# Ranks' products between two tiles of a down step, routing steps moved, norms of chunk 1 shared, last group's row additions moved

### What is the reference?

```python
xn = _layernorm(x, axis=-1)
# attention: one head of width 256, batches of 1024 tokens
q = einsum('bte,de->btd', xn, Wq) + bq;  k = ... Wk, bk;  v = ... Wv, bv
z = einsum('bqk,bkd->bqd', softmax(einsum('bqd,bkd->bqk', q, k) / sqrt(256)), v)
# ffn: 16 experts of hidden size 128, the best 2 of each token; a shared one of 512
gates = softmax(xn @ Wg.T);  scores, inds = top_k(gates, 2);  scores /= sum(scores)
y = sum over the 2 of scores * (silu(xn @ We_gate.T) * (xn @ We_up.T)) @ We_down.T
shared = silu(xn @ Ws_gate.T) * (xn @ Ws_up.T) @ Ws_down.T
y = y + sigmoid(xn @ Wsg.T) * shared
out = x + z + y
```

### Which lines change?

It splits a `down` step into its two tiles on TensorE and puts `ranks` between the two tiles of `down` (3, 1), where it had come behind `counts`, ahead of that `down`. `slots` 0 moves from ahead of the `hidden` and `shared_sum` parts of step 25 to behind them, `slots` 1 into step 27 behind its gated product, and `slot_parts` with it. The splits of experts 6, 8 and 9 move by one or by part of a step. The norms of chunk 1 are made by VectorE for two tiles and by ScalarE for two, where ScalarE had made four. The high and low parts of weights 3 come behind these norms. In the last group of attention all four `rows` steps stand behind the maxima, between the low parts of the probabilities, where two had stood between the scores and two at the end.

```diff
@@ -107,6 +107,10 @@
 
     def down(c, m, ahead, amid, behind):
         steps.append(("down", c, m))
+
+        if (c, m) == (3, 1):
+            steps.append(("ranks",))
+        steps.append(("down_second", c, m))
         steps.extend(ahead)
         if m == 1:
             hidden_held()
@@ -126,8 +130,8 @@
 
 
     beside = {
-        0: ([("router_split",), ("root", 1), ("stats", 2)], [("invert", 1), ("weights_lo", 3)], []),
-        1: ([("weights_hi", 3), ("norm", 1)], [("logits", 0), ("weights_lo", 4), ("weights_hi", 4)], []),
+        0: ([("router_split",), ("root", 1), ("stats", 2)], [("invert", 1)], []),
+        1: ([("norm", 1), ("weights_hi", 3), ("weights_lo", 3)], [("logits", 0), ("weights_lo", 4), ("weights_hi", 4)], []),
         2: ([], [("tokens_in", 1)], [("stats", 3)]),
         3: ([], [], [("stats", 4)]),
         4: ([("weights_lo", 5)],
@@ -154,14 +158,15 @@
         21: ([], [("logits_turn", 7)], [("best_experts", 3)]),
         22: ([], [("choices",), ("hot", 0)], []),
         23: ([("hot", 1)], [], []),
-        24: ([("counts",)], [], [("ranks",), ("expert_split", 5)]),
-        25: ([("slot_sums",), ("slots", 0), ("slots", 1)], [("expert_split", 6)], []),
-        26: ([], [("slot_parts",)], []),
-        27: ([], [], [("slot_hots", 0), ("slot_hots", 1), ("blocks", 0)]),
+        24: ([("counts",)], [], [("expert_split", 5)]),
+        25: ([("slot_sums",)], [], [("slots", 0)]),
+        26: ([], [("expert_split", 6)], []),
+        27: ([], [("slots", 1), ("slot_parts",)], [("slot_hots", 0), ("slot_hots", 1), ("blocks", 0)]),
         28: ([("expert_split", 7)], [], []),
         30: ([("slot_hots", 2)], [], []),
         31: ([("rows_map", 0), ("rows_map", 1)], [], []),
-        32: ([("expert_split", 8)], [("expert_split", 9)], []),
+        32: ([], [("expert_split", 8)], []),
+        33: ([], [("expert_split", 9)], []),
         34: ([], [("slot_hots", 3), ("slot_hots", 4)], []),
         35: ([("rows_map", 2)], [], []),
         36: ([("rows_map", 3), ("slot_hots", 5), ("rows_map", 4), ("slot_hots", 6)], [], []),
@@ -233,10 +238,12 @@
         steps += scores(g, 1)
         if g == 1:
             steps += probs(new - 1)
-        steps += [("scores_max", g, 1), *rows(new)]
+
+        late = g == GROUPS - 1
+        steps += [("scores_max", g, 1), *([] if late else rows(new))]
         if g:
             steps += weigh(old if g < GROUPS - 1 else old - 1)
-        steps += [*scores(g, 2), ("scores_max", g, 2), *rows(new + 1)]
+        steps += [*scores(g, 2), ("scores_max", g, 2), *([] if late else rows(new + 1))]
         steps += [*scores(g, 3), ("scores_max", g, 3)]
         if g in (1, 3):
             steps.append(("keys_load", g // 2 + 2))
@@ -256,9 +263,10 @@
         else:
             steps += [("probs", new - 1), *weigh(old), ("tops", g), ("probs_lo", new - 1), ("tops_max", g),
                       *weigh(old + 1), ("spread", g), ("less", new), ("less", new + 1), ("less", new + 2),
-                      *[("probs", new + t) for t in range(CT)], ("probs_lo", new), ("less", new + 3), *weigh(old + 2),
-                      ("probs_lo", new + 1), *weigh(old + 3), ("probs_lo", new + 2), ("probs_lo", new + 3),
-                      *rows(new + 2), *rows(new + 3), *sum((weigh(new + t) for t in range(CT)), [])]
+                      ("probs", new), ("probs", new + 1), ("probs", new + 2), ("probs_lo", new), ("less", new + 3),
+                      ("probs", new + 3), *rows(new), *weigh(old + 2), ("probs_lo", new + 1), *rows(new + 1),
+                      *weigh(old + 3), ("probs_lo", new + 2), *rows(new + 2), ("probs_lo", new + 3), *rows(new + 3),
+                      *sum((weigh(new + t) for t in range(CT)), [])]
     return steps
 
 
@@ -573,7 +581,7 @@
 
 
         def normed_away(c):
-            return 2 if c == 0 else 0
+            return 2 if c < 2 else 0
 
         def normed_before(c):
             return sum(CT - normed_away(k) for k in range(c + 1))
@@ -583,8 +591,8 @@
             return 6 if m == 0 else 4
 
         def norms_wait(e, c):
-            if c == 0:
-                e.wait_ge(normed_v, normed_away(0))
+            if normed_away(c):
+                e.wait_ge(normed_v, sum(normed_away(k) for k in range(c + 1)))
             e.wait_ge(normed_a, normed_before(c))
 
 
@@ -852,25 +860,25 @@
                             tokens, gate)
                     product(ps[:, bu, :], lambda p, k: shared_w[:, p, j * BANK + (KD + k) * P:j * BANK + (KD + k + 1) * P],
                             lambda q, k: xT_of(c)[:, q, k, :], up)
-                elif kind == "down":
-                    c, m = a
-                    b, prev = 6 + m, before[("down", c, m)][1]
-                    if (c, m) == (0, 0):
-                        e.wait_ge(shift_made, 2)
-                        e.wait_ge(shared_lo, 6)
-                    if prev is not None:
-                        e.wait_ge(shared_added, 2 * nth[prev])
-                    for n in (2 * m, 2 * m + 1):
-                        at, total = 0, SJ * len(PASSES)
-                        for j in range(SJ):
-                            if n == 0:
-                                e.wait_ge(hT_lo, SJ * c + j + 1)
-                            for p, q in PASSES:
-                                ins = e.matmul(ps[:, b, (n % 2) * D:(n % 2 + 1) * D], hT[:, p, j, n * P:(n + 1) * P],
-                                               shared_w[:, q, 2 * KD * SH + j * D:2 * KD * SH + (j + 1) * D],
-                                               start=(at == 0), stop=(at == total - 1))
-                                at += 1
-                        ins.then_inc(downed, 1)
+                elif kind in ("down", "down_second"):
+                    (c, m), b = a, 6 + a[1]
+                    n, at, total = 2 * m + (kind == "down_second"), 0, SJ * len(PASSES)
+                    if kind == "down":
+                        prev = before[("down", c, m)][1]
+                        if (c, m) == (0, 0):
+                            e.wait_ge(shift_made, 2)
+                            e.wait_ge(shared_lo, 6)
+                        if prev is not None:
+                            e.wait_ge(shared_added, 2 * nth[prev])
+                    for j in range(SJ):
+                        if n == 0:
+                            e.wait_ge(hT_lo, SJ * c + j + 1)
+                        for p, q in PASSES:
+                            ins = e.matmul(ps[:, b, (n % 2) * D:(n % 2 + 1) * D], hT[:, p, j, n * P:(n + 1) * P],
+                                           shared_w[:, q, 2 * KD * SH + j * D:2 * KD * SH + (j + 1) * D],
+                                           start=(at == 0), stop=(at == total - 1))
+                            at += 1
+                    ins.then_inc(downed, 1)
                 elif kind == "last_down":
 
                     (m, late), c = a, NCH - 1
@@ -1280,10 +1288,11 @@
                     e.wait_ge(inverted, 5 * n - 1)
                     e.scalar_tensor_tensor(out=negm[:, ts], in0=moments[:, ts, 0], scalar=-1.0, in1=rstd[:, ts],
                                            op0=ALU.mult, op1=ALU.mult).then_inc(inverted, 1)
-                elif kind == "norm" and a[0] == 0:
-                    e.wait_ge(inverted, inverse_of(0))
-                    for n in range(normed_away(0)):
-                        normed(e, 0, n, normed_v)
+                elif kind == "norm" and normed_away(a[0]):
+                    c = a[0]
+                    e.wait_ge(inverted, inverse_of(c))
+                    for n in range(normed_away(c)):
+                        normed(e, c, n, normed_v)
                 elif kind == "router_split":
                     e.wait_ge(router_hi, 1)
                     remainder(router[:, :, RLO:RLO + RC], router_f[:, :, :], router[:, :, 0:RC], router_lo)
```

### What did one profiled run look like?

The page is one execution under the profiler, slowest core; times in us unless marked ns, Lnnn a source line. Parts: engine busy times, 40 slices in busy tenths (PEclk is TensorE's granted clock), DMA queues, the critical chain, the costliest instruction groups (busy, mean ns, idle before and its releaser), DMA issues.

```text
span 522.8 us, 10090 instructions
## 1 busy us (share of the span) xinstructions
PE 514.4 (98%) x3492; PEld 470.5 (90%) x3493; DVE 403.6 (77%) x839; ACT 280.9 (54%) x467; POOL 173.8 (33%) x162
## 2 busy tenths in 40 slices
PE   8999999999999999999999999999999999999997
PEld 7798988878889999999999888989989898989897
DVE  5889457898887686767775378996987869697996
ACT  4777775246655464555554448273735536272652
POOL 0001021111005777777750432524060705133410
PEclk9999999999999999999999999999999999999999
DMA  8927275101113655886585710622062202112111
GB/s 310 398 103 276 87 294 221 61 31 47 46 60 112 195 181 182 245 292 192 177 151 149 251 41 15 219 66 86 21 206 77 82 30 71 52 39 82 42 51 61
DMA packets 29888, 69.29 MB, mean 133 GB/s; under 512 B 5008, under 2 KB 9488, under 8 KB 28816
## 3 DMA queue, kind: packets, MB, share of 16 engines
q1 hardware_dynamic: 22496, 49.68, 26.2%
q0 software_dynamic: 6912, 18.88, 13.6%
q10 hardware_dynamic: 432, 0.09, 0.1%
HBM read 41.37 MB, written 27.26 MB: 131 GB/s over the span
## 4 chain that ended last, share of the span: by engine, by line
PE 86%; DVE 6%; ACT 3%; issue 2%; DMA 1%; POOL 0%; SPq 0%; POOLq 0%; DVEq 0%
PE ps L732 52%; PE ps L939 11%; PE ps L738 8%; PE ps L869 7%; PE ps L971 6%; PE ps L824 1%; DVE probs_f L1570 1%; DMA stage_gu<-in_shared 1%; PE ps L833 1%; DVE acc L1346 1%; ACT probs_f L1240 1%; ACT xn L1075 1%; DMA blk_x<-rows,row 1%; PE ps L886 1%; POOL blk_x L699 0%
## 5 line engine op out<-in xcount | busy, mean ns | idle before, releaser
L719 POOL DMA_INDIRECT rows_y<-ytab,slot x64 | 75.9, 1186 | 135.9 <-DVE acc L1585 120.0
L699 POOL DMA_INDIRECT blk_x<-rows,row x80 | 83.5, 1044 | 58.9 <-DVE row L1450 31.5
L732 PE MATMUL ps<-vv,pT 128*128 128x258 f32 x768 | 97.6, 284 | 0.0
L732 PEld LDWEIGHTS ps<-vv,pT 128*128 128x128 f32 x768 | 95.1, 189 | 1.0
L732 PE MATMUL ps<-xT,shared_w 128*128 128x512 f32 x384 | 93.0, 394 | 1.6 <-DVE sil L1327 1.4
L732 PEld LDWEIGHTS ps<-xT,shared_w 128*128 128x128 f32 x384 | 70.7, 188 | 17.0 <-issue 2.2
L732 PE MATMUL ps<-qT,xbT_hi 128*128 128x512 f32 x256 | 79.5, 392 | 0.5 <-ACT scored_t L1055 0.3
L939 PE MATMUL ps<-expert_w,blk_xT 128*128 x480 | 66.6, 288 | 0.1
L939 PEld LDWEIGHTS ps<-expert_w,blk_xT 128*128 128x128 f32 x480 | 59.7, 190 | 0.5 <-issue 0.5
L732 PEld LDWEIGHTS ps<-qT,xbT_hi 128*128 128x128 f32 x256 | 46.9, 188 | 10.2 <-DVE vv L1250 0.6
L1240 ACT ACTIVATE probs_f<-probs_f 128x1024 f32<-128x1024 f32 x32 | 33.6, 1049 | 35.4 <-DVE probs_f L1570 35.4
(11 more groups left out here) (163 smaller groups left out, 861.1 us busy)
## 6 DMA issues: line engine op xcount, KB each, us to landing
ytab<-blk_y SPq DMA_DIRECT2D x40, 256.0 KB, 2.9
keys<-xT SPq DMA_DIRECT2D x8, 1024.0 KB, 5.6
stage_e<-in_experts SPq DMA_DIRECT2D x16, 384.0 KB, 3.0
rows<-xn SPq DMA_DIRECT2D x8, 512.0 KB, 3.1
xbT_hi<-keys SPq DMA_DIRECT2D x8, 512.0 KB, 6.0
xbT_lo<-keys SPq DMA_DIRECT2D x8, 512.0 KB, 7.7
out<-acc SPq DMA_DIRECT2D x32, 128.0 KB, 1.7
acc<-in_x SPq DMA_DIRECT2D x7, 512.0 KB, 8.9
```

What stands on the lines that cost most here:

```text
L699: e.indirect_dma_start(out=blk_x[:, q, n, :], out_offset=None, in_=rows, in_offset=bass.IndirectOffsetOnAxis(ap=row[:, 2 * b + n:2 * b + n ...
L719: e.indirect_dma_start(out=rows_y[:, r, k, :], out_offset=None, in_=ytab, in_offset=bass.IndirectOffsetOnAxis(ap=slot[:, k, i:i + 1], axis=0),
L732: ins = e.matmul(dst, stationary(p, k), moving(q, k), start=(n == 0), stop=(n == total - 1))
```

### How long did it take before?

| what | value |
|---|---|
| median of 3 runs | 525.09 us |
| the profiled execution | 524.75 us, span 522.8 us |
| TensorE busy | 514.4 us (98%) |
| VectorE busy | 403.6 us (77%) |
| ScalarE busy | 280.9 us (54%) |
| GpSimd busy | 173.8 us (33%) |
| granted TensorE clock | full over the span |
| TensorE busy from 480 us to the end, of 43 us | 39.4 us |
| one pass of `slots` (four in all), VectorE | 0.69 us |

### What happened to the run time?

New time over old: 0.9959, so close to no change.

The changed kernel takes 523.37 us (median of six runs, 522.61 to 523.84) where the kernel before took 525.11 us (six runs, 524.87 to 525.85). The ratio is 0.9959, with a 95% interval of 0.9950 to 0.9969: the medians lie 1.74 us or 0.33% apart, and the interval of the ratio is 1.6 to 2.6 us. The profiled execution took 523.49 us, with a span of 521.5 us where it was 522.8.

What follows compares the result with a forecast made beforehand. The prediction took TensorE, busy 514.4 of 522.8 us, to bound the kernel, with only short waits to win. Its terms, 0.8 + 0.7 + 0.3 - 0.4 = 1.4 us less, gave 523.7 us, range 522.8 to 524.9.

Steps and rivals of the forecast that it cites:

- Ranks between two tiles: Ahead of the ranks' products: with one down tile between, TensorE's 0.79 us wait for the widened totals goes; 0.8 us won.
- Slots and the split behind: Routing, TensorE's 1.12 us wait for the gated product: slots 1 leaves the path, slots 0 stays; 0.7 us won.
- a case with 0.8 us of waiting left: Routing: the later GpSimd subtraction stretches a pass of slots 0 by 1.1 us, so TensorE still waits 0.8 us.
- even odds: Routing: subtraction stretches slots 0, leaving 0.8 us of waiting, or doesn't, leaving none; the prediction took half, 0.7 us won.
- Norms of chunk 1: Chunk 1: two norms fewer let ScalarE copy the logits some 0.3 us earlier; most of TensorE's 0.30 us wait goes.
- the part that the prediction held back: Chunk 1: the weights' parts, now behind the norms, give back a part of the gain; no separate size given.
- Last group: Last attention group: a 1.00 us addition pair delays the second low part to about 511.5, wanted at 511.06; 0.4 us lost.

### Why was the prediction right, and which of its terms were mis-sized?

The prediction was 523.7 us with a range of 522.8 to 524.9; the kernel took 523.37 us where it had taken 525.11 us. It had four terms: a wait ahead of the ranks' products, a wait behind the slots steps, the norms of chunk 1, and a loss in the last group. The places and the signs of all four were right, and two sizes were too small, by 0.98 us together. That the total came out 0.33 us from the forecast is in part luck, as a smaller gain at the ranks (by 0.16 us), a larger loss in the last group (0.08) and more time in a stretch that the prediction left out (0.30) took half of this back.

**The main cause.** The kernel is faster because TensorE, busy 98% of the span before, lost two waits around the routing. From the first down step of chunk 3 to the first gate product of chunk 6 it took 32.45 us before and 30.41 us after, 2.04 us less. With both slots steps put back ahead of VectorE's low parts of the hidden values, and nothing else, the stretch grew by 1.38 us, and TensorE waited 1.10 us for the gated product; with the ranks' products put back ahead of the whole down step it grew by 0.64 us. Together these are 2.02 of the 2.04 us. The slots steps are worth that much only with GpSimd's split of expert 6 moved out of their way; see below.

**Ranks between two tiles: forecast 0.8 us, measured 0.64.** TensorE waited 0.79 us for the widened totals; with one tile of the down step between, it doesn't. With the products put back ahead of the whole down step the wait of 0.79 us was there again and cost 0.64 us in the stretch.

**Slots and the split behind: forecast 0.7 us, measured 1.38.** This is the term that was mis-sized most. The prediction priced a full removal of the wait at the 1.12 us of its row, where the stretch gave 1.38, and took the middle between that and a case with 0.8 us of waiting left. It gave even odds to whether GpSimd's subtraction, now later, would stretch a pass of slots 0 as it had stretched a low part from 0.69 to 1.80 us. It didn't: in the changed kernel the multiplication of slots 0 begins at 106.45 us, 0.20 us ahead of the subtraction, keeps its 0.68 us, and it is the subtraction that takes 2.18 us, where it takes 1.83 to 1.85 us in the kernels in which it starts first. With only the split of expert 6 put back one step earlier the subtraction began 0.79 us ahead of the multiplication, which then took 1.60 us, TensorE waited 0.45 us, and the stretch grew by 0.79 us. So the sequence of the two, not their overlap alone, decides who pays, and the move of the split is part of the gain. Of the two halves of the even odds the kernel got the better one by 0.20 us.

The Trainium skill states this, on the page "SBUF — State Buffer", section "SBUF: two separate sides": between a GpSimd instruction that reads SBUF and a VectorE instruction with two SBUF inputs or in a two-port mode, the one that starts first holds the shared pair of ports for its whole length, and the other is blocked. The traces agree: a multiplication of two SBUF operands that starts first takes 0.68 us and one that starts second 1.60 us. The reduction of the slots, with one SBUF operand, takes 0.69 us beside the subtraction in the changed kernel, and that agrees too. A forecast by this rule would still have needed the two start times to within 0.2 us.

**What made the wait of 1.12 us before.** The prediction named both the four passes of 0.69 us and the low part stretched to 1.80 us. Which of them counts depends on the kernel around them. In the kernel before, moving the split alone took away all but some 0.3 us of this wait. In the changed kernel TensorE comes to these gate products sooner (7.21 us after the start of the first down step of chunk 3, before it was 7.84), and there the passes alone bring 1.10 us of waiting back. Moving the split alone in the kernel before won only 0.49 us: the subtraction then met a cast, stretched it from 0.18 to 1.50 us, and TensorE waited 0.35 us one gate product later.

**Norms of chunk 1: forecast 0.3 us, measured 0.60.** With all four norms back on ScalarE and the parts of weights 3 ahead again, the stretch from TensorE's first gate product to that of chunk 1 was 13.74 us, as before, against 13.13 us. The prediction expected ScalarE's copy of the logits some 0.3 us earlier and took the 0.30 us of TensorE's wait as all that could be won. The copy began 0.61 us earlier (9.46 us after the first gate product before, 8.85 in the changed kernel), and the wait that its row gives as 0.30 us was worth 0.55: from the start of chunk 1's transposes to the gate product behind them it went from 1.34 to 0.79 us. ScalarE's two norms fewer are 0.97 us less (2.07 to 1.10), and 0.26 us of that goes into a wait for VectorE ahead of the norms, which the weights' high part had filled. That may be the part that the prediction held back.

**Last group: forecast 0.4 us lost, measured 0.48.** A pair of row additions of 1.00 us, at 506.95 us, stands ahead of the second low part, which ends at 509.69 us when TensorE has been ready since about 509.3 (500.60 + 3 x 2.9); the last 144 products take 18.02 us in place of 17.54. With the additions back at their old places they take 17.54 us again, and the kernel takes 523.12 us. That the additions hadn't held the maxima was right as well: those transposes wait 0.24 or 0.25 us for them with and without the additions between.

**What the sum left out.** By the parts put back, the gain is 0.64 + 1.38 + 0.60 - 0.48 = 2.14 us; the medians give 1.74, and the interval of the ratio is 1.6 to 2.6. In the trace 0.30 us go between 127 and 500 us, mostly to a wait for the gathered rows of the second pair of blocks (0.38 us). The kernel before with only the split of expert 6 moved waits there too, 0.44 us, and the other variants 0.20 to 0.40, so it doesn't come from one of the four parts; the trace of the kernel before shows no such wait of TensorE. Whether that is the transfer's own scatter stays open, as it wasn't tested by itself. The splits of experts 8 and 9, which moved as well, lie in this stretch and weren't put back alone. The start of the first gate product lies between 11.32 and 12.19 us from one execution to another, which alone is half of the gain.

### What carries over to other kernels?

When one engine is busy 98% of the span, take its own groups as milestones and compare the time between them, stage by stage; parts worth 0.5 us showed there to 0.1 us (84.13 to 84.20 us in five traces), while medians of a few runs only showed their sum. A stretch of 374 us scattered by 0.9 us, so keep the milestones near the change. A small step that waits for another engine goes between two tiles of a long one; side work of a second engine goes behind what that engine still owes the first. Before such side work is moved, look up what GpSimd runs at its new time and which of the two will start first. Price a short wait of TensorE by the stretch around it, not by the wait in its row.

### What did the runs show of the hardware that had not been expected?

- A VectorE instruction and a GpSimd subtraction of 1.84 us that overlap: whichever starts second pays. VectorE's multiplication took 1.60 us in place of 0.68 when it started 0.79 us later, and 0.68 us when it started 0.20 us earlier, with 2.18 us for the subtraction.
- A cast of 64 elements a partition, from SBUF to SBUF, with only one input, took 1.50 us in place of 0.18 beside the subtraction, as long as that still ran; why an instruction of one input was held, no run here shows. The gated product, which reads one operand from PSUM, kept its 0.68 us beside the subtraction in the changed kernel.
- Most waits for another engine cost TensorE more than their row says: 1.10 us shown was 1.38 us in the stretch, 0.30 shown was 0.55, and 0.26 shown was 0.48. The idle time of the weight loads in the same places came nearer: 1.49, 0.54 and 0.46 us. The wait for the totals was the other way, with 0.79 us shown and 0.64 won; why, no run here shows.
